# Cross-attention over 1500 context rows: steps of two tiles in a mirrored order, and queries prepared during the fill

## The edit

A step now takes two tiles, u for tiles 2u and 2u+1. TensorE's order within it is: four row transposes, both projections (Y for the even tile, XK for the odd one), the even tile's scores, the weighting of the two tiles of the step before, the odd tile's scores. ACT computes three banks of exponentials and then the fourth for the even tile, the fourth and then the three for the odd one; the odd tile's fourth bank of scores is XK. The even tile's first three banks and the odd tile's are the same. DVE and POOL work on both tiles in one instruction of twice the elements, and so do the copies of the transposed rows. The head sums of `select` go into Y and are copied to SBUF. Buffers kp, kc and cth/ctl hold two tiles each, 2, 3 and 2 deep (3, 4 and 3 single ones before); prob is three deep, v9 twelve. Projections run 4 steps ahead, row transposes 5.

Of the 8 query chunks, three run alone; the others run one per step of the loop from step -6 on. Their transposes are DMA transposes, their Newton steps and one of their copies are on GpSimd, another copy is on ACT. The second half of x is loaded after the key and value weights. Buffers of the ffn part share space with earlier ones; its work is the same.

```diff
-KT_BUFS, KP_BUFS, K_BUFS, C_BUFS, R_BUFS = 6, 3, 4, 3, 3
+KT_BUFS, KP_BUFS, K_BUFS, C_BUFS, R_BUFS, P_BUFS = 6, 2, 3, 2, 3, 3
+NU = NT // 2
 CX_BUFS = 6
 CT = 2
 CHUNKS = PAIRS // CT
-AHEAD_P, AHEAD_N, AHEAD_T = 7, 4, 9
+AHEAD_P, AHEAD_N, AHEAD_T = 4, 3, 5
 SEL_W = 4 * VW
-VB = 10
+VB = 12
 LN_EPS, RMS_EPS = 1e-5, 1e-6
...
+        x_pair = XC[:].rearrange("p (e c m) -> p e c m", e=2, c=IC)
+        kv_banks = (Y, XK)
...
+            def load(u):
+                if 2 * u >= CX_BUFS:
+                    sp.wait_ge(t1_done, u - CX_BUFS // 2 + 1)
+                for T in (2 * u, 2 * u + 1):
+                    n, tile = T // TILES, T % TILES
+                    sp.dma_start(cx[0:MT, T % CX_BUFS], rows[n, :, tile]).then_inc(ctx_loaded[T % CX_BUFS], 16)
+
+            def keys_transposed(u):
+                sp.wait_ge(kp_done, u + 1)
+                for e in range(2):
+                    T = 2 * u + e
+                    if T >= KT_BUFS:
+                        sp.wait_ge(sc_done, T - KT_BUFS + 1)
+                    sp.dma_start_transpose(kt[:, T % KT_BUFS], kp[:, u % KP_BUFS, e].rearrange("p h a d -> p (h a d)")
+                                           ).then_inc(kt_ready[T % KT_BUFS], 16)
+
+            def queries_transposed(c):
+                sp.wait_ge(q_done, c + 1)
+                for i in range(CT):
+                    sp.dma_start_transpose(q_t[:, c * CT + i],
+                                           q4[:, c % 2, i * H:(i + 1) * H].rearrange("p h a d -> p (h a d)")
+                                           ).then_inc(q_t_ready[c], 16)
+
+            ahead = CX_BUFS // 2 + AHEAD_T - AHEAD_N + 1
+            for u in range(CX_BUFS // 2):
+                load(u)
+            for v in range(1 - CHUNKS - 1, NU - AHEAD_N):
+                if is_pair(v + AHEAD_N):
+                    keys_transposed(v + AHEAD_N)
+                if is_chunk(v + CHUNKS):
+                    queries_transposed(v + CHUNKS)
+                if CX_BUFS // 2 <= v + AHEAD_N + ahead < NU:
+                    load(v + AHEAD_N + ahead)
...
+            def keys_repeat(u):
+                pool.wait_ge(lo_done, u + 1)
+                parts = kp[:, u % KP_BUFS].rearrange("p e h a d -> p (e h) a d")
                 nc.gpsimd.tensor_copy(parts[:, :, 2:4], parts[:, :, 0:2]).then_inc(kp_done, 1)
 
-            for u in range(NT // 2 + 1):
-                if u < NT // 2:
+            def queries_rsqrt(c):
+                pool.wait_ge(q_msd, c + 1)
+                nc.gpsimd.tensor_tensor(q_half[:], q_ms[:], c_half[:].rearrange("p e h -> p (e h)"), ALU.mult)
+                pool.wait_ge(q_r0, c + 1)
+                nc.gpsimd.tensor_tensor(q_n1[:], q_r[:], q_r[:], ALU.mult).then_inc(q_nw, 1)
+                pool.wait_ge(q_nw, c * 4 + 1)
+                nc.gpsimd.tensor_tensor(q_n2[:], q_n1[:], q_half[:], ALU.mult).then_inc(q_nw, 1)
+                pool.wait_ge(q_nw, c * 4 + 2)
+                nc.gpsimd.tensor_tensor(q_n3[:], q_n2[:], c_three[:].rearrange("p e h -> p (e h)"), ALU.add).then_inc(q_nw, 1)
+                pool.wait_ge(q_nw, c * 4 + 3)
+                if c > 0:
+                    pool.wait_ge(q_hat, c)
+                nc.gpsimd.tensor_tensor(q_root[:], q_n3[:], q_r[:], ALU.mult).then_inc(q_nw, 1)
+
+            def queries_repeat(c):
+                pool.wait_ge(q_lo, c + 1)
+                parts = q4[:, c % 2]
+                nc.gpsimd.tensor_copy(parts[:, :, 3], parts[:, :, 2]).then_inc(q_done, 1)
+
+            for v in range(-CHUNKS, NU - AHEAD_P + 1):
+                u = v + AHEAD_P
+                if is_chunk(v + CHUNKS):
+                    queries_rsqrt(v + CHUNKS)
+                if is_pair(u):
                     keys_eps(u)
-                if u > 0:
-                    keys_repeat(2 * u - 2)
-                if u < NT // 2:
+                if is_pair(u - 1):
+                    keys_repeat(u - 1)
+                if is_pair(u):
                     keys_rsqrt(u)
-                if u > 0:
-                    keys_repeat(2 * u - 1)
+                if is_chunk(v + CHUNKS):
+                    queries_repeat(v + CHUNKS)
...
+            def context_hi(u):
+                act.wait_ge(t1_done, u + 1)
+                nc.scalar.copy(cth[:, u % C_BUFS], x_pair).then_inc(cth_ready, 1)
+
+
...
+            def queries_hi(c):
+                act.wait_ge(q_hat, c + 1)
+                if c >= 2:
+                    act.wait_ge(q_t_ready[c - 2], 32)
+                nc.scalar.copy(q4[:, c % 2, :, 0:2], q_sb[:, c % 2].rearrange("p h (o d) -> p h o d", o=1)
+                               .broadcast_to((P, CT * H, 2, DH))).then_inc(q_hi, 1)
+
...
-            def exps(T, half, done):
+            def exps_main(T):
 
                 act.wait_ge(sc_done, T + 1)
-                dst = prob[0:MT, T % 2, half * 896:half * 896 + 896].rearrange("p (a n) -> p a n", a=2)
-                nc.scalar.activation(dst, S[0:MT, 2 * half:2 * half + 2, 0:448], ACT.Exp,
-                                     scale=DH ** -0.5).then_inc(done, 1)
+                dst = prob[0:MT, T % P_BUFS, 0:3 * CHUNKS_K * N].rearrange("p (a n) -> p a n", a=3)
+                nc.scalar.activation(dst, S[0:MT, 0:3, 0:CHUNKS_K * N], ACT.Exp, scale=DH ** -0.5
+                                     ).then_inc(exp_main, 1)
+
+            def exps_fourth(T):
+
+                act.wait_ge(sc_done, T + 1)
+                nc.scalar.activation(prob[0:MT, T % P_BUFS, 3 * CHUNKS_K * N:4 * CHUNKS_K * N],
+                                     fourth(T)[0:MT, 0:CHUNKS_K * N], ACT.Exp, scale=DH ** -0.5
+                                     ).then_inc(exp_fourth, 1)
 
...
-            for T in range(-AHEAD_T, NT + 2):
-                if T > TILES and T % TILES == 1:
-                    weighted_out(T // TILES - 1)
-                if is_rows(T + AHEAD_P):
-                    drain_projection(T + AHEAD_P)
-                if is_rows(T):
-                    exps(T, 0, expa_done)
-                    exps(T, 1, expb_done)
-                if 0 < T + 1 + AHEAD_T < NT:
-                    context_hi(T + 1 + AHEAD_T)
-                if is_rows(T + AHEAD_P) and (T + AHEAD_P) % 2:
-                    keys_estimate((T + AHEAD_P) // 2)
+            for u in range(FIRST, NU + 1):
+                c = u - FIRST + Q_ALONE
+                if is_chunk(c):
+                    rows_out(c)
+                if is_chunk(c - 1):
+                    queries_estimate(c - 1)
+                if is_pair(u + AHEAD_P):
+                    drain_projection(u + AHEAD_P, 1)
+                if is_chunk(c - 1):
+                    queries_hi(c - 1)
+                if is_chunk(c):
+                    queries_out(c)
+                if is_pair(u):
+                    exps_main(2 * u)
+                    exps_fourth(2 * u)
+                if u > 0 and 2 * u % TILES == 0:
+                    weighted_out(2 * u // TILES - 1)
+                if is_pair(u):
+                    exps_fourth(2 * u + 1)
+                    exps_main(2 * u + 1)
+                if is_pair(u + 1 + AHEAD_T):
+                    context_hi(u + 1 + AHEAD_T)
+                if is_pair(u + 1 + AHEAD_P):
+                    drain_projection(u + 1 + AHEAD_P, 0)
+                if is_pair(u + AHEAD_P):
+                    keys_estimate(u + AHEAD_P)
...
+            def keys_out(u, e, free):
+                dve.wait_ge(sq_done, 2 * u + e + 1)
+                nc.vector.tensor_copy(kc[:, u % K_BUFS, e], kv_banks[e][:, 0:256].rearrange("p (h d) -> p h d", d=DH)
+                                      ).then_inc(free, 1)
+
+            def keys_ms(u):
+                nc.vector.tensor_reduce(kms[:, u % R_BUFS].rearrange("p e h -> p (e h)"),
+                                        ksq[:].rearrange("p e h d -> p (e h) d"), AX.X, ALU.add).then_inc(ms_done, 1)
+
...
+            def end_got(t):
+                dve.wait_ge(sel_done, t + 1)
+                if t > 0:
+                    dve.wait_ge(att_done, t)
+                nc.vector.tensor_copy(got[:], Y[:, 0:H * VW]).then_inc(got_done, 1)
 
...
+            for u in range(FIRST, NU + 1):
+                c = u - FIRST + Q_ALONE
+                if is_chunk(c - 1):
+                    queries_ms(c - 1)
+                t, late = u // TILES - 1, u % TILES
+                if is_pair(u + AHEAD_P):
+                    keys_out(u + AHEAD_P, 1, z_free)
+                if 0 <= t < PAIRS - 1 and late == 0:
+                    end_got(t)
+                if is_pair(u + AHEAD_P):
+                    keys_ms(u + AHEAD_P)
+                if is_pair(u + AHEAD_N):
+                    keys_norm(u + AHEAD_N)
+                    keys_hi(u + AHEAD_N)
+                    keys_lo(u + AHEAD_N)
+                if is_chunk(c - 1):
+                    queries_norm(c - 1)
+                if is_chunk(c + 1):
+                    rows_normed(c + 1)
+                if is_chunk(c - 1):
+                    queries_lo(c - 1)
```

(164 more changed lines are left out.)

289 lines of the change are left out of this document (112 added, 177 removed).

## The computation

```python
# x [32,56,256], ctx [32,1500,256], Wq/Wk/Wv [256,256], W_gate [16,256], W_qkv [768,256]
def xattn(x, context, Wq, Wk, Wv):                 # 32 heads of 8
    q = rmsnorm((x @ Wq.T).reshape(b, n, 32, 8).transpose(0, 2, 1, 3))
    kv = concatenate([context @ Wk.T, context @ Wv.T], -1).reshape(b, m, 32, 8, 2)
    k = rmsnorm(kv[..., 0].transpose(0, 2, 1, 3)); v = kv[..., 1].transpose(0, 2, 1, 3)
    attn = softmax(einsum('bhnd,bhmd->bhnm', q, k) * 8 ** -0.5)
    return einsum('bhnm,bhmd->bhnd', attn, v).transpose(0, 2, 1, 3).reshape(b, n, 256)
def ffn(x, W_gate, W_qkv):                         # 16 heads of 16
    gating = softmax(x @ W_gate.T); one = one_hot(argmax(gating), 16)
    q, k, v = split(x @ W_qkv.T, 3)
    k = einsum('bth,bthd->btd', one, k); v = einsum('bth,bthd->btd', one * max(gating), v)
    att = softmax(causal_mask(einsum('bhqd,bkd->bhqk', q, k) / 4))
    return einsum('bhqk,bkd->bhqd', att, v) -> [b, T, 256]
x = x + tanh(g_xattn) * xattn(layernorm(x), ctx, Wq, Wk, Wv)
out = x + tanh(g_ffn) * ffn(layernorm(x), W_gate, W_qkv)
```

## The kernel as it stood

| what | value |
|---|---|
| median of three runs | 1406.45 us |
| profiled execution, its own time | 1406.97 us |
| its span in the trace | 1405.1 us |
| TensorE matmul busy | 1333.2 us (95%) |
| TensorE weight loads busy | 964.9 us (69%) |
| ACT busy | 1167.1 us (83%) |
| DVE busy | 1035.3 us (74%) |
| POOL busy | 687.3 us (49%) |
| chain of waits, share on TensorE | 84% |
| chain of waits, share on ACT | 9% |

### Its profile

How to read it: one execution, slowest core, us unless ns; L and a number is a source line. 1 busy time by engine, 2 the same in 40 slices (tenths; PEclk the granted TensorE clock), 3 DMA queues, 4 the chain that set the end, 5 groups by cost and what they waited for, 6 DMA issues and landing times.

```text
span 1405.1 us, 63700 instructions
## 1 busy us (share of the span) xinstructions
PE 1333.2 (95%) x26346; PEld 964.9 (69%) x26346; DVE 1035.3 (74%) x2783; ACT 1167.1 (83%) x2588; POOL 687.3 (49%) x1620
## 2 busy tenths in 40 slices
PE   3679999999999999999999999999999999987997
PEld 2547777777777777777777777777777777765775
DVE  7857777777777777777776777777777777773886
ACT  2749989898989898989898998989898989883554
POOL 2035555555555555555554555555555555552443
PEclk9999999999999999999999999999999999997998
DMA  6038777778778777777778877877788787761000
GB/s 128 5 73 135 133 127 131 126 131 126 135 126 132 125 134 127 131 126 135 127 132 133 124 135 126 133 128 131 127 132 124 133 127 133 129 105 20 15 18 25
DMA packets 462011, 159.49 MB, mean 114 GB/s; under 512 B 408331, under 2 KB 461723, under 8 KB 461726
## 3 DMA queue, kind: packets, MB, share of 16 engines
q1 hardware_dynamic: 461726, 155.42, 66.5%
HBM read 52.86 MB, written 1.84 MB: 39 GB/s over the span
## 4 chain that ended last, share of the span: by engine, by line
PE 84%; ACT 9%; issue 3%; DVE 2%; DMA 1%; SPq 1%; POOL 1%; POOLq 0%; DVEq 0%; ACTq 0%
PE Y L1023 35%; PE PV L1048 22%; PE XC L966 9%; PE S L1033 7%; ACT prob L734 5%; PE XK L1063 2%; PE Y L467 2%; ACT pvs L742 1%; ACT v L718 1%; PE PV L513 1%; PE S L487 1%; PE XK L463 1%; PE S L502 1%; PE S L992 1%; ACT ksq L721 1%
## 5 line engine op out<-in xcount | busy, mean ns | idle before, releaser
L734 ACT ACTIVATE prob<-S 125x896 f32<-125x896 f32 x768 | 666.6, 931 | 4.3 <-PE S L1033 4.3
L1048 PE MATMUL PV<-prob,v 125*27 125x168 f32 (+1 forms) x9216 | 372.5, 294 | 5.8 <-ACT pvs L742 4.6
L635 POOL COPY kp<-kp 128x512 f16<-128x512 f16 x384 | 234.7, 611 | 253.4 <-DVE kp L882 253.4
L857 DVE COPY kc<-Y 128x256 f32<-128x256 f32 x384 | 163.2, 425 | 260.3 <-ACT ksq L721 259.6
L1048 PEld LDWEIGHTS PV<-prob,v 125*27 125x27 f32 (+1 forms) x9216 | 248.5, 103 | 50.7 <-issue 6.8
L1023 PE MATMUL Y<-w_hi,cth 128*128 128x512 f32 x768 | 272.2, 435 | 7.1 <-DVE kc L857 7.0
L614 POOL TENSOR_TENSOR kme<-kms,c_eps 128x64 f32<-128x64 f32 x192 | 83.6, 436 | 328.2 <-DVE kms L861 328.2
L1023 PE MATMUL Y<-w_hi,ctl 128*128 128x512 f32 x768 | 242.4, 396 | 0.0
L1023 PE MATMUL Y<-w_lo,cth 128*128 128x512 f32 x768 | 241.3, 395 | 0.0
L718 ACT COPY v<-Y 128x256 f32<-128x256 f32 x384 | 144.0, 375 | 103.8 <-PE Y L1023 103.8
L1033 PEld LDWEIGHTS S<-q_t,kt 32*128 32x128 f16 x12288 | 105.8, 91 | 147.0 <-issue 147.0
(11 more groups left out here) (148 smaller groups left out, 1393.7 us busy)
## 6 DMA issues: line engine op xcount, KB each, us to landing
cx<-in_ctx_dram SPq DMA_DIRECT2D x384, 125.0 KB
kt<-kp SPq DMA_TRANSPOSE x384, 3.7
xs<-in_x_dram SPq DMA_DIRECT2D x4, 448.0 KB
out_dram<-xs SPq DMA_DIRECT2D x32, 56.0 KB
wn_qkv<-in_L_ffn_W_qkv_dram SPq DMA_DIRECT2D x1, 768.0 KB, 11.4
xs<-in_x_dram SPq DMA_DIRECT2D x4, 64.0 KB
wn_q<-in_L_xattn_Wq_dram SPq DMA_DIRECT2D x1, 256.0 KB, 7.8
wn_kv<-in_L_xattn_Wk_dram SPq DMA_DIRECT2D x1, 256.0 KB, 9.8
```

What stands on the lines that cost most here:

```text
L635: nc.gpsimd.tensor_copy(parts[:, :, 2:4], parts[:, :, 0:2]).then_inc(kp_done, 1)
L734: nc.scalar.activation(dst, S[0:MT, 2 * half:2 * half + 2, 0:448], ACT.Exp, scale=DH ** -0.5).then_inc(done, 1)
L857: nc.vector.tensor_copy(kc[:, T % K_BUFS], Y[:, 0:256].rearrange("p (h d) -> p h d", d=DH)).then_inc(y_free, 1)
L1048: tail = nc.tensor.matmul(PV[32 * quad:32 * quad + heads * VW, at * N:(at + heads) * N], v9[0:MT, T % VB, h * VW:(h + heads) * VW], prob[0 ...
```

## Measured

Change in run time: -1.7%.

The kernel after the change takes 1383.26 us (median of four runs, 1379.85 to 1386.79) against 1406.47 us before (median of four): a ratio of 0.9833, with a 95% interval of 0.9805 to 0.986. That is 23 us less. It is the fastest of the four, which differ with the mean granted clock of TensorE: 1379.85 us at 0.980, 1381.87 at 0.974, 1384.64 at 0.971 and 1386.79 at 0.970.

A forecast was written before the change was run, and what follows sets the result against it. The prediction took TensorE, busy 596.1 of 600 us, to bound the main loop, with ACT having about a tenth to spare. It summed 1406 - 38 + 11 + 2 - 7 = 1374 us, range 1348 to 1404.

The forecast's parts named there:

- The main cause: Main loop, TensorE: less switching between kinds of matmul saves 0.2 us of 5.96 a step, about 38 us over 192 steps.
- The slower case, 1431 us through ACT: Main loop: ACT delays scores 0.3 us a step, making it 6.06 us; kernel near 1431 us; chance of slower 0.10.
- The boundary term (11 us): Batch pair ends: new waits for copied sums and weighted output between exponentials, 0.7 us for each of 16, 11 us added.
- The start (7 us): Before full pace: five query chunks run beside the fill, so full pace comes some 7 us earlier.
- full pace: Loop start: TensorE 10.00 us busy per 10 us, reached near 100 us before the change; expected some 7 us earlier.
- The prediction's 7 us of VectorE work a step: Fill: DVE still has about 7 us of work for each of six steps with query chunks beside the fill.
- The drain, the last steps of the loop (2 us): End of the loop: a longer drain adds 2 us.

## Review

### Why the prediction was right, and which terms were off

**The main cause, as predicted, is the order of work on TensorE.** The prediction said that TensorE has no idle time to give and that only the cost of going from one kind of matmul to another could fall. With the old order (each tile's projection, scores and weighting in turn) put back in a kernel that kept all the rest, and ACT given room, the kernel took 1412.43 us, against 1383.26 us with the mirrored order (like work of two tiles side by side) and 1406.47 us before. So the order is worth about 29 us, more than the whole gain of 23, and the rest of the change, two banks for projections, two-tile instructions, the new query stage, does not make the loop faster by itself. A step takes 5.78 us mirrored and 6.00 us in the old order; two tiles took 5.96 us before. The 0.22 us alone would make 42 us over 192 steps; the old order gets some of it back at the boundaries and by a steadier clock. The prediction read its price from starts: a projection pair in the middle takes 0.47 us, the first one 0.55, the last one 0.56, so 0.17 us for a joined pair of projections; the trace after shows 0.16. For weightings and transposes together it guessed 0.05; scores and weightings gained 0.06, and the transposes cost 0.03 more. It summed 0.2 us a step or 38 us in all; 0.18 us was measured, or 35.

The Trainium skill, TensorEngine Tiling (Array Packing), Key Properties, says that changing the tiling mode, not just the tile, drains TensorE. The page has no price for a change. The traces agree in part. The matmuls here come in three forms (128 rows by 128, 32 rows, 27 columns), the old order changes form six times in two tiles and the mirrored one four times, and the two-tile kernel with the old order and the kernel before, six changes each, take 6.00 and 5.96 us. But with the old order a first projection pair takes 0.54 us behind the row transposes, which have its own form, and 0.57 us behind the weightings, which have another, against 0.47 in the middle. So about 0.08 us of the 0.17 comes wherever a block of projections begins, with or without a change of form; how much of the rest is the change, no run here separates.

**That the sum came close is in part luck.** The forecast was 1374 us. It charged 11 us to the boundaries (the ends of batch pairs, where the head sums are computed), which came to under 1 us, and it had nothing for the clock (4.5 us) and the slow steps (7.5 us). Errors of 10 and 12 us nearly cancel.

**The slower case, 1431 us through ACT, did not come.** It feared that ACT would delay the scores by 0.3 us a step. ACT was busy 545.2 of 600 us, and between 150 and 1200 us TensorE waited for an exponential once, for 0.5 us. That the fear was no idle one shows in the old order put back without making room on ACT: there the odd scores waited 0.15 us for the fourth exponential and the kernel took 1438.77 us.

**The boundary term (11 us) was read from the wrong side.** The prediction added 0.7 us for each of 16 batch pairs, for the wait until the sums are copied and for the weighted output between two exponentials. Over regular steps, a boundary cost 3.34 + 5.15 - 2 x 2.98 = 2.53 us before and costs 8.08 + 6.07 - 2 x 5.78 = 2.59 us after. The new waits are there, 0.43 us ahead of the head sums and 0.31 us until they are copied, close to the 0.7 of the prediction. But the old kernel paid 0.19 us ahead of its head sums and 0.29 us at the end of the other batch of the pair, and its head sums held TensorE for 1.90 us from start to start where the new ones take 1.80; the prediction had not set this against its charge. What the prediction did not have is the clock: three times the granted clock fell from its upper level (2.4 GHz) to its lower one (1.2) behind such a boundary (means of 0.72 and 0.85 in two stretches of 4 us), the step took 7.53 to 7.63 us instead of 6.08, and 4.5 us went. In the 4 us ahead, TensorE had been busy 3.57 us. In the trace without the head sums of the first 15 pairs the loop's clock stayed at 1.00, and in the three traces that have falls in the loop, all 13 start 1.8 to 3.0 us after a group of head sums. With the old order, boundaries kept, it stayed at 1.00 in both traces, so the boundary alone does not decide it.

**Slow steps were not foreseen (7.5 us).** One step in four takes 0.05 to 0.5 us longer, mostly with pauses inside the odd tile's scores in which TensorE waits for no semaphore. Before, the steps were even at 2.98 us but for a handful. Leaving out the context loads changed little (6.7 us), and the old order with ACT given room has such steps too (12.0 us). The Trainium skill, Runtime: NRT & Kernel Launch, Instruction fetch mechanics, describes an instruction buffer refilled by DMA in blocks of 16 KiB. The profile after has 211 instruction packets on one queue, 3.46 MB in all, 16.4 KB each, which agrees with the size. They go with the pauses: 28 of the 30 steps with a pause of 0.1 us or more have such a packet starting 2.8 to 3.1 us after the step's first transpose, and 10 of the 124 others do. That the refill makes the pause was not tested.

**The start (7 us) was right in size and wrong in its reason.** The first head sums came 6.7 us earlier, but the prediction gave this to the five query chunks that run beside the fill, and expected full pace 7 us earlier. Full pace came no earlier (first regular transposes at 101.34 us before, 101.87 after); by then four tiles had been scored instead of two. With all eight chunks ahead of the loop again, the head sums came at 166.00 instead of 165.86 us and the kernel took 1385.48 us (1375.69 to 1388.79), the same within the spread. The prediction's 7 us of VectorE work a step rests on no row. Of the 6.7 us, 12 shorter steps account for 2.2. In the fill before, four projections in a row waited 1.08 us each for DVE to empty the only bank, and a tile took 2.94 us, two of them 5.88; with two banks and the queries ahead of the loop, a pair takes 3.24 to 4.86 us. That is the likely source of the rest; no run took the second bank away.

**The drain, the last steps of the loop (2 us), was too small.** Where no projections are left, three steps took 18.6 us after (1229.45 to 1248.07) and six tiles 14.3 us before (1259.25 to 1273.57). That is 4.3 us, part of it with the clock down in both, and between the last two head sums 3.2 us are lost in all. From there to the end 4.4 us are gained, which was not taken apart.

From the first head sums to the fifteenth the pieces are: 168 steps at 0.18 us gained (30.2), boundaries 0.8 lost, clock 4.5, slow steps 7.5, which makes 17.4 us of the 19.1 measured. Of the 1.7 us left, 0.8 are two slow tiles of the kernel before (3.49 and 3.31 us instead of 2.98), 0.3 are slow steps behind the fifteenth head sums, and about 0.5 are steps of 5.75 instead of 5.78 us.

### What to carry to other kernels

On an engine that is busy throughout, look at the distance from start to start where one kind of matmul follows another, and put like work side by side: here that was worth 0.2 us in 6, though busy time and waits showed nothing to gain. Before charging a new wait at a boundary, read what the old kernel pays at the same place. When one order is tested against another, give the other engines their room in both, or the test measures them.

### What the runs showed of the hardware that was not expected

- The granted clock fell in a loop in which TensorE was busy 594.6 of 600 us, behind a stretch with 3.57 of 4 us busy and 16 narrow head-sum matmuls; it cost 1.5 us each time. It fell three times in the kernel after and five times each with the queries first and without the context loads, always within 3.0 us of the start of the head sums.
- TensorE stood idle, for 0.28 us in one place, between score matmuls with no semaphore between them. With the context loads left out 37 steps were slow, 28 of them steps that are slow with the loads too. In 28 of the 30 steps with a pause of 0.1 us or more, a 16384-byte instruction packet started about 2.6 us ahead of it.
- Two streams of the same matmuls, neither with a wait in a regular step, differed by 0.22 us in 6 us with their order; 0.16 of it lies at the projections, whose first pair took 0.54 us even behind matmuls of the same form, against 0.47 in the middle.
